# Second attention's weights prepared in pieces, adapter rows gathered last, products of ones ahead of expert 0

## The diff under test

The transpose of rows36 stays in step 1, through bank 6, and cols36 is copied earlier in it. The transposes of wk1, wv1, wo1 and the product of wq1 go from step 1 to step 2, their copy wT_g too. The three spread copies go from step 1 to step 4. The w2 products and copies go from step 2 to step 8 (through bank 3), those of w3 from step 3 to step 9 (bank 4); wgc stays in step 3. All eight adapter gathers stand behind the last expert's row gathers, and VectorE's sum of them goes from expert 6 to expert 7. Five products of ones into bank 0 stand ahead of expert 0's first transposes.

```diff
--- before.py
+++ after.py
@@ -43,6 +43,7 @@
 ACT_FROM, POOL_FROM = 19, 27
 STEP = CAP + P
 TO_P = 1.5 * 2.0 ** 23 * P
+BRIDGE = 5
 WARM_UP = 19
 HALF = CAP // 2
 AHEAD = 5
@@ -307,7 +308,9 @@
         s_marked_act = sem("s_marked_act")
         s_marked_pool = sem("s_marked_pool")
         s_apart = sem("s_apart")
+        s_wgc = sem("s_wgc")
         s_wgc_ev = sem("s_wgc_ev")
+        s_w3_ev = sem("s_w3_ev")
         s_place = sem("s_place")
         s_table = sem("s_table")
         s_row_of = sem("s_row_of")
@@ -559,13 +562,11 @@
                     pool.indirect_dma_start(out=b_sel[0:PICKS, :], out_offset=None, in_=bA,
                                             in_offset=bass.IndirectOffsetOnAxis(ap=ids_c[:], axis=0)
                                             ).then_inc(s_abg, 16)
-                if 2 <= e < 6:
-                    for i in range(2 * (e - 2), 2 * (e - 2) + 2):
-                        pool.indirect_dma_start(out=a_rows[:, i, :], out_offset=None,
-                                                in_=WA.rearrange("a o d -> (a o) d"),
-                                                in_offset=bass.IndirectOffsetOnAxis(ap=a_idx[:, i:i + 1], axis=0)
-                                                ).then_inc(s_ag, 16)
-
+
+            for i in range(PICKS):
+                pool.indirect_dma_start(out=a_rows[:, i, :], out_offset=None, in_=WA.rearrange("a o d -> (a o) d"),
+                                        in_offset=bass.IndirectOffsetOnAxis(ap=a_idx[:, i:i + 1], axis=0)
+                                        ).then_inc(s_ag, 16)
 
             pool.wait_ge(s_vec_in, 16)
             pool.wait_ge(s_y_out, 16 * EXPERTS)
@@ -648,6 +649,17 @@
                 if on(k, 1):
                     act.wait_ge(s_maxed, j)
                     act.activation(exp_g[:], diff_g[:], ACT.Exp).then_inc(s_exped, 1)
+                if k == 1:
+                    act.wait_ge(s_cT, 1)
+                    act.activation(cols36[:], bank[6][:, 0:36], ACT.Copy).then_inc(s_cT_ev, 1)
+                if k == 2:
+                    act.wait_ge(s_wT, 1)
+                    act.activation(wT_g[:].rearrange("p n d -> p (n d)"), bank[6][:, :], ACT.Copy).then_inc(s_wT_ev, 1)
+                if k == 4:
+                    act.wait_ge(s_cT_ev, 1)
+                    for i, c in enumerate((32, 34, 35)):
+                        last = act.activation(spread[:, i, :], ident, ACT.Identity, bias=cols36[:, c:c + 1], scale=0.0)
+                    last.then_inc(s_wT_ev, 1)
                 if on(k, 5):
                     act.wait_ge(s_logit, j - 4)
                     act.activation(tiles(lg_all, j - 5),
@@ -670,22 +682,8 @@
                                    ACT.Copy)
                     act.activation(v_all[hi, bass.ds(PER * j, PER), 1, :], v[lo].rearrange("p (t d) -> p t d", t=PER),
                                    ACT.Copy).then_inc(s_v_ev, 1)
-                if k == 1:
-                    act.wait_ge(s_wT, 1)
-                    act.activation(wT_g[:].rearrange("p n d -> p (n d)"), bank[6][:, :], ACT.Copy).then_inc(s_wT_ev, 1)
-                    act.wait_ge(s_cT, 1)
-                    act.activation(cols36[:], bank[5][:, 0:36], ACT.Copy).then_inc(s_cT_ev, 1)
-                    act.wait_ge(s_cT_ev, 1)
-                    for i, c in enumerate((32, 34, 35)):
-                        last = act.activation(spread[:, i, :], ident, ACT.Identity, bias=cols36[:, c:c + 1], scale=0.0)
-                    last.then_inc(s_wT_ev, 1)
-                if k == 2:
-                    act.wait_ge(s_w2, 1)
-                    act.activation(w2c[:].rearrange("p n d -> p (n d)"), bank[6][:, 0:3 * D], ACT.Copy)
-                    act.activation(kb2[:], bank[6][:, 3 * D:3 * D + 2], ACT.Copy, scale=SCALE).then_inc(s_w2_ev, 1)
                 if k == 3:
-                    act.wait_ge(s_w3, 1)
-                    act.activation(wvb[:].rearrange("p n d -> p (n d)"), bank[7][:, 0:2 * D], ACT.Copy)
+                    act.wait_ge(s_wgc, 1)
                     act.activation(wgc[:], bank[7][:, GC:GC + EXPERTS], ACT.Copy).then_inc(s_wgc_ev, 1)
                 if on(k, 4):
                     act.wait_ge(s_xT2, j - 3)
@@ -695,6 +693,14 @@
                 if GROUPS <= k < GROUPS + GROUPS // PER:
                     for i in range(PER):
                         turned_ctx(PER * (k - GROUPS) + i)
+                if k == GROUPS:
+                    act.wait_ge(s_w2, 1)
+                    act.activation(w2c[:].rearrange("p n d -> p (n d)"), bank[3][:, 0:3 * D], ACT.Copy)
+                    act.activation(kb2[:], bank[3][:, 3 * D:3 * D + 2], ACT.Copy, scale=SCALE).then_inc(s_w2_ev, 1)
+                if k == GROUPS + 1:
+                    act.wait_ge(s_w3, 1)
+                    act.activation(wvb[:].rearrange("p n d -> p (n d)"), bank[4][:, GC:GC + 2 * D], ACT.Copy
+                                   ).then_inc(s_w3_ev, 1)
 
             sweep(step, 5)
 
@@ -869,6 +875,12 @@
                         last = pe.matmul(bank[0][:, GC + t * P:GC + (t + 1) * P], ctx_all[:, PER * j + t, :], fwd,
                                          start=True, stop=True)
                     last.then_inc(s_dft, 1)
+                if k == 2:
+                    pe.wait_ge(s_l1w_in, 64)
+                    pe.wait_ge(s_cT_ev, 1)
+                    for i, w in enumerate((wk1, wv1, wo1)):
+                        pe.transpose(bank[6][:, i * D:(i + 1) * D], w[:], ident)
+                    pe.matmul(bank[6][:, 3 * D:4 * D], wq1[:], centre, start=True, stop=True).then_inc(s_wT, 1)
                 if on(k, 2):
                     pe.wait_ge(s_chosen, j - 1)
                     if k > 2:
@@ -888,7 +900,7 @@
                 if on(k, 3):
                     pe.wait_ge(s_sv, j - 2)
                     if k == 3:
-                        pe.wait_ge(s_w2_ev, 1)
+                        pe.wait_ge(s_wT_ev, 1)
                     if k > GROUPS:
                         pe.wait_ge(s_agg, j - 3)
                     elif k > 3:
@@ -899,9 +911,7 @@
                     last.then_inc(s_inv, 1)
                 if on(k, 2):
                     pe.wait_ge(s_sT_ev, j - 1)
-                    if k == 2:
-                        pe.wait_ge(s_cT_ev, 1)
-                    else:
+                    if k > 2:
                         pe.wait_ge(s_sv, j - 2)
                     pe.matmul(bank[5][:, 0:GC], fwd, sT_g[:], start=True, stop=True).then_inc(s_spec, 1)
                 if on(k, 5):
@@ -910,6 +920,21 @@
                         last = pe.matmul(bank[7][:, GC + t * EXPERTS:GC + (t + 1) * EXPERTS],
                                          xT2_g[:, t * P:(t + 1) * P], wgc[:], start=True, stop=True)
                     last.then_inc(s_logit, 1)
+                if k == GROUPS:
+                    pe.wait_ge(s_corr_ev, GROUPS)
+                    pe.wait_ge(s_wT_ev, 2)
+                    pe.matmul(bank[3][:, 0:D], woT, centre, start=True, stop=True)
+                    pe.matmul(bank[3][:, D:2 * D], wkT, wqC, start=True, stop=True)
+                    pe.matmul(bank[3][:, 2 * D:3 * D], wkT, spread[:, 0, :], start=True, stop=True)
+                    pe.matmul(bank[3][:, 3 * D:3 * D + 1], wqC, cols36[:, 33:34], start=True, stop=True)
+                    pe.matmul(bank[3][:, 3 * D + 1:3 * D + 2], spread[:, 0, :], cols36[:, 33:34], start=True, stop=True
+                              ).then_inc(s_w2, 1)
+                if k == GROUPS + 1:
+                    pe.wait_ge(s_w2_ev, 1)
+                    pe.wait_ge(s_sT_ev, GROUPS)
+                    pe.matmul(bank[4][:, GC:GC + D], wvT, woC, start=True, stop=True)
+                    pe.matmul(bank[4][:, GC + D:GC + 2 * D], spread[:, 1, :], woC, start=True, stop=False)
+                    pe.matmul(bank[4][:, GC + D:GC + 2 * D], spread[:, 2, :], centre, start=False, stop=True).then_inc(s_w3, 1)
                 if on(k, 0):
                     pe.wait_ge(s_dft_ev, j + 1)
                     if k == 0:
@@ -954,27 +979,12 @@
                                          start=True, stop=True)
                     last.then_inc(s_outp, 1)
                 if k == 1:
-                    pe.wait_ge(s_l1w_in, 64)
-                    for i, w in enumerate((wk1, wv1, wo1)):
-                        pe.transpose(bank[6][:, i * D:(i + 1) * D], w[:], ident)
-                    pe.matmul(bank[6][:, 3 * D:4 * D], wq1[:], centre, start=True, stop=True).then_inc(s_wT, 1)
                     pe.wait_ge(s_rows_in, 80)
-                    pe.transpose(bank[5][:, 0:36], rows36[:], ident[0:36, 0:36]).then_inc(s_cT, 1)
-                if k == 2:
-                    pe.wait_ge(s_wT_ev, 2)
-                    pe.matmul(bank[6][:, 0:D], woT, centre, start=True, stop=True)
-                    pe.matmul(bank[6][:, D:2 * D], wkT, wqC, start=True, stop=True)
-                    pe.matmul(bank[6][:, 2 * D:3 * D], wkT, spread[:, 0, :], start=True, stop=True)
```

(16 more changed lines are left out.)

## The computation

```python
x = x + L0_xattn(layernorm(x), ctx)        # autocorrelation: rfft, product, irfft, top 4 delays
x = x + L0_ffn(layernorm(x))               # 8 experts, 2 per token, 512 slots each, 128 -> 512 -> 128
# attention of 64 queries on 64 keys of the same sequence, masked:
q, k, v = layernorm(x) @ Wq1 + bq1, ctx @ Wk1 + bk1, ctx @ Wv1 + bv1
x = x + layernorm(softmax(mask(q @ k.T / sqrt(128))) @ v @ Wo1 + bo1) * g0 + beta0
# adapter: one weighted sum of 8 picked matrices
x = x + x @ sum(weights[i] * W[ids[i]]).T + sum(weights[i] * b[ids[i]])
```

## Where the time went without the edit

| what | before |
|---|---|
| median time | 232.75 us |
| profiled execution: its own time, its span | 234.04 us, 231.9 us |
| busy: TensorE, VectorE, GpSimd, ScalarE | 181.3, 140.4, 126.3, 113.6 us |
| granted TensorE clock 20.0 to 26.8 us; 26.8 to 57 us | 0.75; 1.00 |
| granted TensorE clock 86 to 93 us; 100 to 156 us | 0.85; 1.00 |
| TensorE busy 33 to 57 us, of 24 us | 23.97 us |
| ScalarE in step 1: wT_g, cols36, spread | 0.60, 0.19, 0.98 us |
| expert 0's first layer, first half, second half | 3.53, 1.99 us |
| last row gather of expert 1 ends on GpSimd | 96.0 us |
| last expert's outputs (y_g) leave VectorE; first output gather | 160.1 us; 163.28 us |

### One profiled run, no edit

One profiled execution on the slowest core, in us unless ns is written; L12 is line 12 of the kernel. 1 busy time (PEld: TensorE's weight loads), 2 busy tenths in 40 slices (PEclk: granted clock), 3 DMA queues, 4 the chain that ended last, 5 costly groups with the idle time before them and its releaser, 6 DMA issues.

```text
span 231.9 us, 4094 instructions
## 1 busy us (share of the span) xinstructions
PE 181.3 (78%) x1128; PEld 142.7 (62%) x1128; DVE 140.4 (61%) x604; ACT 113.6 (49%) x313; POOL 126.3 (54%) x140
## 2 busy tenths in 40 slices
PE   7885999999788876899798798995045777777970
PEld 2674999998686765678367377664033544544750
DVE  4684588889887894178445515441035566779771
ACT  2469788786434695433532523543013444445730
POOL 5232005555566467778778778000678888885230
PEclk9999799999999998899999999999555799999999
DMA  6949992000000001112331322111121111221011
GB/s 209 294 92 342 301 294 89 23 23 25 17 30 27 25 0 48 46 45 79 90 93 38 98 76 60 57 45 47 34 57 45 45 43 36 71 59 45 23 48 45
DMA packets 19768, 18.35 MB, mean 79 GB/s; under 512 B 2544, under 2 KB 16166, under 8 KB 19622
## 3 DMA queue, kind: packets, MB, share of 16 engines
q1 hardware_dynamic: 17370, 13.40, 19.3%
q0 software_dynamic: 2368, 4.73, 7.6%
q10 hardware_dynamic: 12, 0.00, 0.0%
HBM read 13.93 MB, written 4.19 MB: 78 GB/s over the span
## 4 chain that ended last, share of the span: by engine, by line
POOL 45%; issue 20%; PE 16%; DVE 8%; DMA 4%; ACT 4%; DVEq 2%; SPq 0%; POOLq 0%; ACTq 0%
POOL xr_g L552 12%; POOL y_all L575 12%; POOL xh_g L534 6%; POOL a_rows L564 5%; PE bank L1073 5%; POOL rstd L582 3%; PE bank L1063 3%; PE bank L843 3%; POOL h_g L542 2%; POOL rstd L528 2%; DMA expert_rows_in<-xh_g 2%; POOL x_all L523 2%; PE bank L924 1%; DMA xr_g<-expert_rows_in,row_of 1%; DMA expert_rows_out<-y_g 1%
## 5 line engine op out<-in xcount | busy, mean ns | idle before, releaser
L575 POOL DMA_INDIRECT y_all<-expert_rows_out,from_slot x32 | 30.8, 962 | 27.0 <-DMA expert_rows_out<-y_g 18.3
L552 POOL DMA_INDIRECT xr_g<-expert_rows_in,row_of x32 | 34.6, 1082 | 11.6 <-issue 9.1
L743 ACT ACTIVATE h_g<-bank,cols 128x512 f32<-128x512 f32 x32 | 21.7, 687 | 30.9 <-PE bank L1063 30.1
L1073 PE MATMUL bank<-w_all,h_g 128*128 (+1 forms) x256 | 29.9, 275 | 0.0
L1073 PEld LDWEIGHTS bank<-w_all,h_g 128*128 128x128 f32 x256 | 29.3, 192 | 0.5 <-issue 0.5
L1063 PE MATMUL bank<-xrT_g,w_g 128*128 128x512 f32 x56 | 25.2, 592 | 0.0
L528 POOL TENSOR_TENSOR rstd<-ve,cst 128x2 f32<-128x2 f32 x8 | 5.7, 716 | 29.8 <-DVE ve L1344 29.8
L1510 DVE SCALAR_TENSOR_TENSOR x_all<-y_all,gate,x_all 128x128 f32<-128x128 f32 x32 | 10.2, 348 | 15.9 <-DMA y_all<-expert_rows_out,from_slot 15.3
L582 POOL TENSOR_TENSOR rstd<-ve,cst 128x2 f32<-128x2 f32 (+2 forms) x13 | 12.8, 986 | 9.9 <-DVE ve L1564 7.0
L1424 DVE COPY w_g<-w_all 128x512 f32<-128x512 f32 x8 | 3.8, 480 | 22.5 <-PE bank L1063 15.2
L1063 PEld LDWEIGHTS bank<-xrT_g,w_g 128*128 128x128 f32 x56 | 10.1, 190 | 10.0 <-issue 9.8
(11 more groups left out here) (254 smaller groups left out, 510.5 us busy)
## 6 DMA issues: line engine op xcount, KB each, us to landing
w_all<-in_L_ffn_w SPq DMA_DIRECT2D x1, 2048.0 KB, 9.4
expert_rows_out<-y_g SPq DMA_DIRECT2D x8, 256.0 KB, 2.3
mask_i<-in_mask_Bx1xS_ik SPq DMA_DIRECT2D x1, 1024.0 KB, 7.2
expert_rows_in<-xh_g SPq DMA_DIRECT2D x8, 128.0 KB, 1.8
out<-fin_g SPq DMA_DIRECT2D x8, 128.0 KB, 1.8
ctx_all<-in_ctx SPq DMA_DIRECT2D x1, 768.0 KB, 7.7
cst<-in_constants SPq DMA_DIRECT2D x1, 640.0 KB, 4.7
x_all<-in_x SPq DMA_DIRECT2D x2, 256.0 KB, 3.6
```

Source lines behind the costliest of these rows:

```text
L552: pool.indirect_dma_start(out=xr_g[:, e % 2, c, :], out_offset=None, in_=xbuf, in_offset=bass.IndirectOffsetOnAxis(ap=row_of[:, e * SC + c ...
L575: pool.indirect_dma_start(out=y_all[:, t, k, :], out_offset=None, in_=ybuf, in_offset=bass.IndirectOffsetOnAxis(ap=from_slot[:, k, t:t + 1 ...
L743: act.activation(h_g[:, c, :], bank[1 + c][:, :], ACT.Gelu, bias=cols36[:, bass.ds(HC * e + c, 1)]).then_inc(s_gelu, 1)
L1073: last = pe.matmul(bank[6][:, s * D:(s + 1) * D], h_g[:, c, s * P:(s + 1) * P], w2_all[:, bass.ds(e, 1), c, :].rearrange("p a d -> p (a d) ...
```

## A guess before measuring

In the expert stage TensorE was taken as the busy engine, waiting for rows that GpSimd gathers late. Opening 2.7 us plus gathers 5.0 us, products of ones 0, made 7.7 us off, so 225.0 us, range 222.8 to 227.8.

## On the chip

The edit saved 2.9% of the run time.

The changed kernel takes 226.32 us (median of four runs, 225.48 to 227.38) against 232.9 us for the kernel before (median of four, its profiled execution among them), 6.6 us less; the ratio is 0.9713, 95% interval 0.965 to 0.9776. Its profiled execution took 225.59 us with a span of 223.5 us, 8.4 us less than the span of before.

The account below looks back on a forecast made before the run.

Parts of the forecast that it names:

- row gathers behind adapter gathers: Expert stage, row turns of experts 3 to 6: TensorE's waits for gathered rows, 4.97 us together, all reach the end.
- the late sum on VectorE: Expert 7: adapter gathers behind the last row gather end near 146 us, early enough for VectorE's sum.
- 2.7 us from the opening: First attention's steps: net gain from a shorter wait, faster matmuls and moved work, less about 1 us back.
- the slow matmuls since the clock should hold: Step 2, matmuls behind TensorE's wait: half speed goes once the wait shrinks, about 1.4 us off.
- a wait of TensorE for ScalarE in step 2: Step 2: only cols36 stays in step 1 ahead of the wanted copy, 1.4 us off the 1.73 us wait.
- the moved w2 and w3 products: First attention: about 1 us of w2 and w3 matmuls comes off busy steps.
- 1 us given back: Steps 4, 8 and 9: spread (0.98 us) and w2 and w3 work, mostly into waits, cost about 1 us.
- The products of ones, counted 0: Expert 0's first half: clock lifted (3.53 us against 1.99 us), but expert 1's turn already follows its last gather; 0 gained.

## Review

### Why the prediction held, and which terms were off

The total of 225.0 us, range 222.8 to 227.8, holds the measured 226.32 us. Of its three terms one was right, one too small by 0.9 us (4.97 us, measured 5.84) and one too large by 1.6 us (2.7 us, measured 1.09). The two misses partly cancel, so the total came out nearer than its worst term: that is luck.

**The main cause, rightly named: row gathers behind adapter gathers.** The prediction said that TensorE waits before four of the transposes that turn an expert's gathered rows, because GpSimd issues the adapter's eight gathers between those of the experts' rows, that all of it is won, and that the late sum on VectorE stays hidden. With only the adapter's gathers put behind the last row gather and VectorE's sum of them at expert 7, the kernel took 226.8 us against 233.07 us, every wait gone, and the sum ended 1.56 us before VectorE was needed. This is what makes the changed kernel faster. The size was off: 4.97 us were counted from the idle times, and the stretch from the turn of expert 1 to the end of the last expert shrank by 5.84 us (61.56 to 55.72 us). The idle time of a row begins where the matmul before it is modelled to end, and that end lies about 0.15 us behind the start that the next matmul takes when nothing holds it (a group starting at 98.98 us for 3.60 us is followed by a turn at 102.42 us). Four such overlaps are 0.6 us; the turns and layers behind each wait start some 0.05 us later too, 0.2 us in all. Distances from start to start would have given the full sum.

**The step that failed: 2.7 us from the opening, of which 1.4 us from "the slow matmuls since the clock should hold".** The other parts of that step were 1.4 us off a wait of TensorE for ScalarE in step 2 and 1 us for the moved w2 and w3 products, less 1 us given back; together that is 2.8 us, not 2.7. The change is worth 1.09 us in the first attention's steps: the rank counting, where TensorE starts to rank the tokens behind the pipeline, stands 66.73 us behind the first product of step 0 in the kernel before, profiled again, and 65.64 us in the changed one. Other profiles agree: 66.70 us with the adapter part alone, which keeps the opening of before, and 65.63 to 65.73 us in three more with the changed opening. The wait was judged rightly: the matmul behind it comes 1.42 us earlier. But the half clock behind the wait does not come with the wait. The same kernel, with the same 1.73 us wait, ran at clock 1.00 there when it was profiled again, and so did two other kernels that kept this wait; of four profiles with it, one has the half clock behind it. The prediction took one execution's clock for a property of the kernel; that execution took 234.04 us, 1.3 us over the median. Whether such a fall needs a wait ahead of it stays open.

Where the rest of the opening's gain goes can be read from step starts, as distances from the first product of step 0, in us:

| place | kernel before, profiled again | changed | gain |
|---|---|---|---|
| step 2 | 9.00 | 8.52 | 0.48 |
| matmul behind the wait | 14.13 | 12.71 | 1.42 |
| step 3 | 17.26 | 14.80 | 2.46 |
| step 4 | 23.48 | 21.58 | 1.90 |
| step 5 | 29.12 | 27.49 | 1.63 |
| step 6 | 35.32 | 33.94 | 1.38 |
| step 7 | 41.31 | 40.03 | 1.28 |
| rank counting | 66.73 | 65.64 | 1.09 |

By step 3 the gain is 2.46 us without any help of the clock: 1.42 us up to the matmul behind the wait, as forecast, and 1.04 us for the w2 products. The w3 products free 0.68 us more in step 3 (32.23 to 32.91 us in the first profile of before), so moved products give 1.7 us where about 1 us was forecast. But 2.05 us are given back (2.46 + 0.68 - 1.09) where about 1 us was forecast, and most of it in another place. TensorE runs ahead of VectorE: step 3 is 1.24 us longer than its own work accounts for (6.78 us, against 6.22 us with the w3 products), and two waits for VectorE's results stand in its rows (0.47 and 0.35 us of idle time; from start to start 0.64 and 0.56 us more than at these places in the kernel before). TensorE is 2.46 us earlier at the start of this step, but the first of these results, s_g, only 1.36 us (15.86 us behind the first product, against 17.22). Step 4 loses 0.27 us and steps 5 and 6 together 0.35 us; the spread copies stand there (0.97 us of ScalarE in step 4, a wait of 0.27 us behind them), but were not tried alone. From step 7 to the rank counting, with the work put into steps 8 and 9, only 0.19 us are lost. With the w2 and w3 products moved alone, 1.04 us won at step 3 ended as 0.24 us at the rank counting and 232.49 us in time. Term by term the opening is then 1.42 us from the wait, 0 from the clock, 1.72 us from the moved products and 2.05 us given back, 1.09 us in all.

**The products of ones, counted 0: borne out.** Without them the changed kernel took 225.67 us, no more than with them. They were to lift the clock of the first half of expert 0's first layer, and the prediction held that the turn of expert 1's rows waits for its last gather either way. That turn starts 11.6 us after the first row gather on GpSimd, and 1.6 us after the end of expert 1's last one, in the first profiles of both kernels, with the first half at 3.53 us before the change and at 1.97 us after it. Whether the products keep the clock up stays open: the clock held in that place with them, without them in the changed kernel, and in the kernel before when it was profiled again.

The parts sum up: 5.84 + 1.09 = 6.9 us, beside 6.6 us by the first medians and 7.3 us by the second (226.48 against 233.75 us). Timed alone, the adapter part gave 6.3 us and the opening 1.6 us, 7.9 us together; the 95% intervals of these times, 0.8 to 1.6 us either way, don't tell the sums apart. The 8.4 us between the first two profiles are these 6.9 us, and 1.7 us that the clock took from the kernel before in that one execution, less rounding and 0.1 us of a later first product.

### What to carry to other kernels

Where one engine issues gathers in order for two users, put those that are needed late behind those that are waited for; check that the last user still has its data before its engine is asked for it. Size a wait by the distance between starts, in a period with it and one without, not by the idle time in the row. Before counting a slow clock as a term, look whether it stands in the same place in a second profile of the same kernel.

### What was not expected of the hardware

The half clock (1.2 GHz for 2.4) moves between executions of one kernel. The kernel before had it behind the 1.73 us wait of step 2 in one profile (clock 0.57 over 22 to 26 us) and not in the other (1.00). The changed kernel had none between 16 and 150 us in one profile, and in the other it fell behind 2.03 us of idle time ahead of expert 1's turn, of which 1.76 us stood there in the first profile too. The Trainium skill, page "TensorE: Matmul & The Clock Gate", section "Part 1: The HAM clock gate", says that the number of slow matmuls at a kernel's start varies from run to run of the same kernel; the traces here show such a difference in the middle of a kernel, with 1.06 and 0.61 us for the same four matmuls.

What such a stretch costs depends on where it falls: 1.6 us on expert 0's second layer, 1.7 us in step 2, nothing on the first half of expert 0's first layer (3.53 us in place of 1.97), behind which the turn of expert 1 stands 1.6 us after its last row gather anyway. The eight timed runs of the changed kernel lie between 224.94 and 227.42 us; that this spread comes from such stretches is seen in one of them and only inferred for the others.
